# Squares of the weights moved behind the exponential, the last influence moved to the front of its window, and twice as many unread products an iteration on TensorE

## The diff under test

It does several things at once. On ScalarE the four square sums of a unit no longer have a drain each; one drain follows all four, and an Identity with a bias of 1e-36 replaces the guard that GpSimd took as a maximum. The squares of the weights stand behind the exponential of the same iteration, those of W1 one iteration earlier, that of the biases at i = 2. On TensorE an iteration has ten unread products where it had five: one ahead of the influence, two ahead of the directions' transposes, four within the logits (these for the units up to the sixth), three ahead of the trajectory. The last trajectory comes ahead of the transposes of its iteration, and the unread products between the phases are 12, 14 and 6 in place of 16, 18 and 10. The sums of the weights' squares are multiplied ahead of influence 4, into another bank. On VectorE the last unit's influence stands at the head of its window, and one W2 piece of the low split moves from ahead of the last routing window to behind the table.

```diff
@@ -336,10 +337,6 @@
                 pool.wait_ge(s["sumsq"], u + 1)
                 if u >= 2:
                     pool.wait_ge(s["mags"], u - 1)
-                if u >= 1:
-                    pool.wait_ge(s["rmag"], u)
-                pool.tensor_scalar(guarded[:, :], sumsq_in[u % 2][:, :], 1e-36, None, ALU.max).then_inc(s["guarded"], 1)
-                pool.wait_ge(s["guarded"], u + 1)
                 pool.tensor_tensor(rmag[u % 2][:, :], guarded[:, :], half[:, 0:NT], ALU.pow).then_inc(s["rmag"], 1)
             def std_roots(u):
...
@@ -418,9 +415,15 @@
             pe.transpose(log_ps[:, 128:128 + G], gdn[:, :], ident[0:G, 0:G]).then_inc(s["guideT_ps"], 1)
             def infl(u):
+                if u >= 1:
+                    spin(nT_ps[:, :], 1)
                 pe.wait_ge(s["ET"], u + 1)
                 if u >= 1:
                     pe.wait_ge(s["V"], u)
+                if u == 4:
+                    pe.wait_ge(s["sums"], 6)
+                    pe.wait_ge(s["gains"], 1)
+                    pe.matmul(sums_ps, ones[:, :], sums[:, :], start=True, stop=True).then_inc(s["sums_ps"], 1)
                 for k in range(NT):
                     m = pe.matmul(tile_of(infl_ps, k), ET[u % 2][:, k * P:(k + 1) * P], gdz[:, :], start=True, stop=True)
                 m.then_inc(s["infl_ps"], 1)
...
@@ -436,7 +439,7 @@
             def nT_(u):
                 if u >= 1:
                     pe.wait_ge(s["nT_sb"], u)
-                    spin(nT_ps[:, :], 1)
+                    spin(nT_ps[:, :], 2)
                 pe.wait_ge(s["n"], u + 1)
                 for k in range(NT):
                     m = pe.transpose(nT_ps[:, k * P:(k + 1) * P], N[u % 2][:, k, :], ident)
@@ -445,7 +448,7 @@
             def traj(u):
                 if u >= 1:
                     pe.wait_ge(s["nT_sb"], min(u + 2, NU))
-                    spin(nT_ps[:, :], 2)
+                    spin(nT_ps[:, :], 3)
                     pe.wait_ge(s["y"], u)
                 pe.wait_ge(s["V"], u + 1)
                 for k in range(NT):
...
@@ -465,7 +468,7 @@
                     pe.wait_ge(s["slots"], u)
                 pe.wait_ge(s["nT_sb"], min(u + 4, NU))
                 for k in range(NT):
-                    if k in (0, 2) and u < NU - 2:
+                    if k in (0, 1, 2, 3) and u < NU - 2:
                         spin(nT_ps[:, :], 1)
                     m = pe.matmul(log_ps[:, k * E:(k + 1) * E], xT[:, k * P:(k + 1) * P], Wr[:, :], start=True, stop=True)
                 m.then_inc(s["logits_ps"], 1)
...
@@ -494,39 +495,35 @@
             for i in range(0, NU + 4):
                 if i == NU:
                     pe.wait_ge(s["nT_sb"], NU)
-                if NU <= i < NU + 3:
-                    spin(nT_ps[:, :], 3)
                 if i < NU:
                     nT_(i)
                 if i >= 4:
                     rank(i - 4)
+                if i == NU:
+                    traj(NU - 1)
                 if 3 <= i <= NU + 2:
                     xT_(i - 3)
                 if i < NU:
                     sims(i)
                 elif i < NU + 3:
-                    spin(nT_ps[:, :], 3)
+                    spin(nT_ps[:, :], 2)
                 if 3 <= i <= NU + 2:
                     logits(i - 3)
-                if 1 <= i <= NU:
+                if 1 <= i < NU:
                     traj(i - 1)
                 if i < NU:
                     infl(i)
-                if i == 4:
-
-                    pe.wait_ge(s["sums"], 6)
-                    pe.wait_ge(s["gains"], 1)
-                    pe.wait_ge(s["shifted"], 2)
-                    pe.matmul(sums_ps, ones[:, :], sums[:, :], start=True, stop=True).then_inc(s["sums_ps"], 1)
+                elif i < NU + 2:
+                    spin(nT_ps[:, :], 4)
             pe.wait_ge(s["counted"], NU)
             pe.matmul(log_ps[:, 300:300 + E], ones16[:, :], carry16[:, :], start=True, stop=True).then_inc(s["tot_ps"], 1)
-            spin(nT_ps[:, :], 16)
+            spin(nT_ps[:, :], 12)
             pe.wait_ge(s["table"], 1)
-            spin(nT_ps[:, :], 18)
+            spin(nT_ps[:, :], 14)
             pe.wait_ge(s["split_lo"], 1)
-            spin(nT_ps[:, :], 10)
+            spin(nT_ps[:, :], 6)
             def b_xT(count, k):
                 pe.wait_ge(every["xs"], blocks(count(0), k))
...
@@ -589,9 +586,11 @@
             def sumsq(u):
                 act.wait_ge(s["diff"], u + 1)
                 for k in range(NT):
-                    a = act.activation(sq[:, :], Dd[u % 3][:, k // 2, k % 2, :], ACT.Square, accum_out=sumsq_in[u % 2][:, k:k + 1])
-                    act.drain()
-                act.nop().then_inc(s["sumsq"], 1)
+                    act.activation(sq[:, k, :], Dd[u % 3][:, k // 2, k % 2, :], ACT.Square, accum_out=sumsq_in[u % 2][:, k:k + 1])
+                act.drain()
+                if u >= 1:
+                    act.wait_ge(s["rmag"], u)
+                act.activation(guarded[:, :], sumsq_in[u % 2][:, :], ACT.Identity, bias=tiny[:, 0:1]).then_inc(s["sumsq"], 1)
             def tanh(u):
                 act.wait_ge(s["mags"], u + 1)
...
@@ -671,19 +670,23 @@
                     sumsq(i + 1)
                 if i in (NU - 1, NU):
                     weights_hi(i - NU + 1)
-                if 1 <= i < 3:
-                    squares(W1, 2 * i - 2)
-                    squares(W1, 2 * i - 1)
-                if 3 <= i < 5:
-                    if i == 3:
-                        squares_bias()
-                    squares(W2, 2 * i - 6)
-                    squares(W2, 2 * i - 5)
                 if i == 0:
                     tanh(1)
                 if 0 <= i < NU:
                     et(i)
+                if 0 < i < 2:
+                    squares(W1, 2)
+                    squares(W1, 3)
+                if i == 2:
+                    squares_bias()
+                if 3 <= i < 5:
+                    squares(W2, 2 * i - 6)
+                    squares(W2, 2 * i - 5)
+                if 0 <= i < NU:
                     np_(i)
+                if i == 0:
+                    squares(W1, 0)
+                    squares(W1, 1)
                 if i != 0 and i + 1 < NU:
                     tanh(i + 1)
...
@@ -781,6 +784,23 @@
                     if k == NT - 1:
                         a.then_inc(s["V"], 1)
+                def weight_sums():
+                    dve.wait_ge(s["infl_ps"], v + 1)
+                    for h in range(2):
+                        a = dve.reciprocal(sv[:, ZI, 2 * h:2 * h + 2].unsqueeze(2), pair(infl_ps[h])[:, :, D:D + 1])
+                    a.then_inc(s["zi"], 1)
+
+                def quotients():
+                    dve.wait_ge(s["zi"], v + 1)
+                    tt(sv[:, Q, :], sv[:, ZI, :], sv[:, MT, :], ALU.mult).then_inc(s["q"], 1)
+
+                def influences():
+                    quotients()
+                    dve.wait_ge(s["q"], v + 1)
+                    dve.wait_ge(s["np"], v + 1)
+                    for k in range(NT):
+                        influence(k)
+
                 def trajectory(k):
                     a = stt(Y[y % 2][:, k, :], tile_of(traj_ps, k)[:, 0:D], sy[:, SS, k:k + 1], X[:, 2 * y + k // 2, k % 2, :], ALU.mult, ALU.add)
                     if k % 2:
@@ -791,18 +811,18 @@
                     if k == NT - 1:
                         a.then_inc(s["n"], 1)
-                if i == 5:
-                    scales(0)
+                if i == NU:
+                    weight_sums()
+                    influences()
                 if do_y:
                     dve.wait_ge(s["traj_ps"], y + 1)
                     for h in range(2):
                         a = ts(sy[:, WI, 2 * h:2 * h + 2].unsqueeze(2), pair(traj_ps[h])[:, :, D:D + 1], EPS_WSUM, None, ALU.max)
                     a.then_inc(s["wsum"], 1)
-                if do_v:
...
@@ -1022,8 +1044,11 @@
                 window(i)
                 if 8 <= i <= 9:
                     split_bias(i - 8)
-                if i in LO_AT:
-                    split_lo(LO_AT.index(i))
+                if i == 9:
+                    split_lo1(0)
+                    split_lo2(0)
+                if i == 10:
+                    split_lo1(1)
             dve.wait_ge(s["tot_ps"], 1)
             dve.tensor_copy(tot[:, :], log_ps[:, 300:300 + E])
@@ -1053,8 +1078,10 @@
             dve.drain()
             ts(blk_row[:, 0:NB], blk[:, 2, :], float(PADROW), None, ALU.min)
             dve.drain().then_inc(s["table"], 1)
-            for q in range(len(LO_AT), E // 2):
-                split_lo(q)
+            split_lo2(1)
+            for q in range(2, E // 2):
+                split_lo1(q)
+                split_lo2(q)
             dve.drain().then_inc(s["split_lo"], 1)
             def b_xl(count, k):
...
```

More of the change, by code:

```diff
@@ L101, in build @@
         epsc = sb("epsc", [P, 1])
+        tiny = sb("tiny", [P, 1])
         warm = sb("warm", [P, 2])
@@ L125, in build @@
         Dd = [sb(f"Dd{i}", [P, 2, 2, D]) for i in range(3)]
```

(24 more changed lines are left out.)

## What the kernel has to compute

```python
d = x[:, 1:] - x[:, :-1]                       # windows of the last 8 differences
n = d / |d|                                    # the direction, 0 where |d| <= 1e-6
w = pos_weights * tanh(2 * |d|)
infl = softmax(2 * cos(n, guide)) @ guide      # 64 guide rows
traj = sum_window((0.6 * n + 0.4 * infl) * w) / sum_window(w)
x1 = layernorm(x + traj)
e = argmax(softmax(x1 @ Wr + br)); gate = max of it    # 8 experts
h = relu((layernorm(x1) * ln_g + ln_b) @ W1[e] + b1[e])
out = layernorm(x1 + gate * (h @ W2[e] + b2[e]))
```

## The kernel as it stood

| | |
|---|---|
| measured time | 204.98 us median of 3 (204.69 to 209.55) |
| profiled execution | 206.08 us, its span 204.3 us, mean granted TensorE clock 0.921 |
| PE / DVE / ACT / POOL busy | 77% / 77% / 74% / 58% of the span |
| 68 to 78 us | PE busy 9.61 us, DVE 8.20, ACT 8.52, POOL 8.34; granted clock 1.00 |
| 88 to 98 us | PE busy 6.11 us, DVE 7.50, ACT 6.74, POOL 8.37; granted clock 0.60 |
| 98 to 108 us | PE busy 6.70 us, DVE 9.02, ACT 1.49, POOL 7.09; granted clock 0.55 |
| first transpose of an expert block (L534) | 113.6 us |

### One profiled run, no edit

The page is one execution under the profiler, slowest core; times in us unless marked ns, Lnnn a source line. Parts: engine busy times, 40 slices in busy tenths (PEclk is TensorE's granted clock), DMA queues, the critical chain, the costliest instruction groups (busy, mean ns, idle before and its releaser), DMA issues.

```text
span 204.3 us, 5576 instructions
## 1 busy us (share of the span) xinstructions
PE 157.1 (77%) x1489; PEld 121.4 (59%) x1489; DVE 156.3 (77%) x780; ACT 150.6 (74%) x444; POOL 119.1 (58%) x207
## 2 busy tenths in 40 slices
PE   0067979789988899748199788998998997999400
PEld 0015637666675767525034578987987986998300
DVE  2363287866899897986987189999999999899900
ACT  2358969888968698649020789999999999898520
POOL 4422231605887887787770402777778778687660
PEclk9999999967999999985559999999999999999965
DMA  5999491000101011011151302222222222211000
GB/s 138 329 381 261 109 296 45 3 0 0 43 18 40 28 40 42 27 41 40 53 162 45 74 20 53 55 67 77 59 77 71 64 81 66 68 41 30 28 11 0
DMA packets 16416, 15.75 MB, mean 77 GB/s; under 512 B 2810, under 2 KB 13142, under 8 KB 16386
## 3 DMA queue, kind: packets, MB, share of 16 engines
q1 hardware_dynamic: 13458, 10.83, 19.2%
q0 software_dynamic: 2272, 4.27, 6.4%
q10 hardware_dynamic: 656, 0.30, 0.5%
HBM read 10.52 MB, written 5.33 MB: 78 GB/s over the span
## 4 chain that ended last, share of the span: by engine, by line
PE 42%; DVE 14%; ACT 13%; POOL 12%; issue 9%; DMA 3%; ACTq 2%; SPq 1%; POOLq 1%; DVEq 0%
POOL rows L367 8%; PE bank L573 8%; PE bank L414 6%; POOL rstd L348 4%; DVE hl L1068 3%; DMA XN<-in_attn_embeddings 3%; PE bank L559 3%; PE bank L561 3%; PE bank L562 3%; PE bank L576 3%; PE bank L563 3%; PE bank L453 3%; ACT R L624 2%; PE bank L425 2%; PE bank L479 2%
## 5 line engine op out<-in xcount | busy, mean ns | idle before, releaser
L402 POOL DMA_INDIRECT out<-OUT,tok x39 | 40.5, 1038 | 26.0 <-issue 25.1
L367 POOL DMA_INDIRECT rows<-R,place x32 | 33.0, 1030 | 9.3 <-issue 8.8
L573 PE MATMUL bank<-W2hl,hh 128*128 x156 | 32.5, 273 | 4.9 <-issue 3.0
L559 PE MATMUL bank<-sel,bias 96*128 96x128 bf16 x156 | 34.4, 220 | 0.0
L561 PE MATMUL bank<-xh,W1h 128*128 128x128 f16 x156 | 34.0, 218 | 0.0
L563 PE MATMUL bank<-xh,W1l 128*128 128x128 f16 x156 | 34.0, 218 | 0.0
L562 PE MATMUL bank<-xl,W1h 128*128 128x128 f16 x156 | 33.9, 217 | 0.0
L414 PE MATMUL bank<-ones 128*128 128x512 bf16 x95 | 30.2, 431 | 0.0
L1068 DVE SCALAR_TENSOR_TENSOR hl<-bank,hh 128x512 f16<-128x512 f32 x39 | 27.0, 691 | 2.5 <-ACT hh L726 2.3
L576 PE MATMUL bank<-W2hl,hl 128*128 x156 | 27.9, 219 | 0.0
L726 ACT ACTIVATE hh<-bank 128x512 f16<-128x512 f32 x39 | 23.3, 597 | 3.3 <-PE bank L563 2.3
(11 more groups left out here) (169 smaller groups left out, 474.7 us busy)
## 6 DMA issues: line engine op xcount, KB each, us to landing
XR<-rows SPq DMA_DIRECT2D x39, 66.0 KB, 1.9
W<-in_ffn_W SPq DMA_DIRECT2D x1, 2048.0 KB, 11.8
X<-in_attn_embeddings SPq DMA_DIRECT2D x2, 512.0 KB, 9.0
X<-in_attn_embeddings SPq DMA_DIRECT2D x1, 768.0 KB
out<-OUT,tok POOLq DMA_INDIRECT x39
XN<-in_attn_embeddings SPq DMA_DIRECT2D x2, 256.0 KB, 8.4
rows<-R,place POOLq DMA_INDIRECT x32, 2.4
C<-in_constants SPq DMA_DIRECT2D x1, 428.0 KB, 5.3
```

Of the source, the lines that this page charges most:

```text
L367: pool.indirect_dma_start(out=rows[:, :], out_offset=bass.IndirectOffsetOnAxis(ap=place[u][:, k:k + 1], axis=0), in_=R[u][:, k, :], in_off ...
L402: pool.indirect_dma_start(out=out[:, :], out_offset=bass.IndirectOffsetOnAxis(ap=tok[k][:, 0:1], axis=0), in_=OUT[k][:, :], in_offset=None ...
L559: pe.matmul(h, bias3[:, c * P:(c + 1) * P], sel, start=True, stop=False)
L573: pe.matmul(y[:, 0:2 * D], hh[k][:, c * P:(c + 1) * P], w, start=c == 0, stop=False)
```

## Timing with the edit

New time over old: 1.0278, so slower.

The changed kernel takes 211.27 us (median of 10 runs, 209.16 to 213.03); the kernel before, timed beside it, 204.94 us. The ratio is 1.0278 with a 95% interval of 1.023 to 1.0326: slower by 2.8%, or 5.7 us. The profiled execution took 212.27 us, its span 210.5 us, at a mean granted TensorE clock of 0.903.

The account below looks back on a forecast made before the run. Limits: ScalarE's chain (35-57 us), GpSimd's scatters alternating with the TensorE-VectorE loop (57-90 us), TensorE's unread products between phases. Savings 1.8 + 1.5 + 0.5 - 0.2 = 3.6 us gave 201.4 us, range 198.3 to 204.6 us.

Parts of the forecast that it names:

- the sum: Whole kernel: savings of 1.8 + 1.5 + 0.5 - 0.2 = 3.6 us, giving 201.4 us.
- The fear of the doubled products: TensorE the limit mid-kernel: five products cost 1.07 us in five iterations, 5.4 us, 206.4 us; slower by over 2%: 0.07.
- the 1 us that the sum counts as gained on GpSimd: From 57 to 90 us: GpSimd loses a guard of 0.23 us in each unit, 1 us gained.
- 0.3 us in each of four iterations: From 57 to 90 us: loss from five more TensorE products, some standing ahead of the influence and the trajectory.
- seven to nine tenths busy: TensorE from 57 to 90 us: its busy share; added products falling into waits cost nothing.
- ScalarE's gain: Three drains fewer from 35 to 57 us, 1.5 us; W1's squares filling idle time in the first windows, 0.5 us.
- the earlier squares of W1: First windows: they fill ScalarE's idle time but delay the second copy of the directions; 0.5 us gained.
- 1.5 + 0.5 - 0.2 = 1.8 us: Before the change of phase: ScalarE's drains, W1's squares moved forward, and the net loss from 57 to 90 us.
- The change of phase: Between the phases: 12 of 44 unread products go and a 1.20 us split piece moves behind the table; 1.8 us saved.
- near 112 us: Between the phases: row load or split plus six products of about 0.21 us ends last, instead of 113.6 to 113.9.

## Afterwards

### Why the prediction was wrong

It forecast 201.4 us, between 198.3 and 204.6 us, and gave 0.07 to a slowdown of over 2%. The kernel took 211.27 us against 204.94 us, a ratio of 1.0278 (1.023 to 1.0326).

**The main cause was missing from the sum.** The change puts the last trajectory on TensorE ahead of the transposes and logits of unit 5. The trajectory may only begin when VectorE has read the trajectory of the unit before it out of the same PSUM banks (the step that forms Y of unit 6). So TensorE stood 2.49 us, ran the trajectory in 3.43 us instead of 2.02 us because the granted clock had fallen from 1.00 to 0.50 meanwhile, and reached the transposes of unit 5 at 84.8 us instead of 78.9 us. VectorE waited 4.48 us for that unit's logits, and the routing of units 5 to 7 and all behind it moved by about 5 us. With only this trajectory put back behind the logits the changed kernel took 207.44 us, a ratio of 1.0132 in place of 1.0278: 3.0 us less. The other way round, the kernel before took 206.51 us (1.005) with the last influence moved forward and 210.61 us (1.0266) with the early trajectory as well, 4.4 us more. The step of the prediction that failed is this one: it named neither the place nor its wait. It priced the instructions that were added and taken away and the moves of the squares and of the split, and put the moved trajectory and the moved influence at nothing, without a reason. How much of the 3.0 to 4.4 us is the wait and how much the lower clock behind it was not tried apart.

The Trainium skill says in "TensorE: Matmul & The Clock Gate", section "Architectural detail: the array is 16× 32×32, not 1× 128×128", that ScalarE's and VectorE's queues are strictly first in, first out, and that TensorE's can pull weight loads ahead of products in flight. The trace agrees in that no product overtook another: TensorE's transposes of unit 5 had their input at 77.9 us (ScalarE's copies began at 76.25 us and took 1.64 us) and still began at 84.82 us, behind the trajectory.

**The influence at the head of its window is the smaller part of the order's cost.** It puts four influences, 1.13 us of VectorE's work, ahead of Y of unit 6. The prediction counted nothing for it. With the trajectory put back, putting the influence back too brought the roots of unit 7 forward by 1.6 us, net of a different start; the time fell from 207.44 to 206.94 us only. In the kernel before, the same move alone added 1.0 us between the roots of unit 5 and those of unit 7 in the trace and gave a ratio of 1.005 (0.994 to 1.016). So the traces show 1.0 and 1.6 us, and the cost in time stays open. (The roots of a unit are GpSimd's powers of -0.5 of its variances; they are used here as marks of how far a kernel has come.)

**The fear of the doubled products was out of size.** The way to a slower kernel that was named, five more products of 0.21 us in each of five iterations on a TensorE that is the limit there, would have cost 5.4 us. (Its 206.4 us leaves out the 1 us that the sum counts as gained on GpSimd; with it the same terms give 205.6 us.) With five products an iteration again the changed kernel took 211.59 us, no less than with ten. In the traces the five products cost 0.7 us from the roots of unit 1 to those of unit 6 (43.4 us with ten, 42.7 us with five), where the sum had 0.3 us in each of four iterations, 1.2 us. TensorE looked seven to nine tenths busy, yet most of the 1.07 us an iteration ran in time that was idle before or that some other engine was setting.

**ScalarE's gain was there and was given back.** For the three drains fewer and the filled idle time of the first windows the sum had 2.0 us. From the roots of unit 1 to those of unit 4 it took 29.0 us before (38.76 to 67.80) and 26.5 us after (39.95 to 66.46), a gain of 2.5 us. Of it 1.6 us lies between units 1 and 2, where the squares of the biases had stood for some 1.1 us in the chain that ended last, and which the prediction did not count as moved; the two intervals behind it gained 0.3 and 0.6 us, and what the drains and what GpSimd's missing guard gave in them was not tried apart. But the earlier squares of W1 did not gain 0.5 us: ScalarE's second copy of the directions began at 20.36 us instead of 19.40 us, and unit 0's roots came 1.3 us later (31.1 to 32.2 us in the five kernels with these squares moved, 28.8 to 30.3 us in the three without). And a lead arriving at unit 4 was partly lost in unit 5: the interval from roots to roots grew from 6.76 to 7.75 us, as GpSimd, which had run back to back, now waited 1.01 us for VectorE's variances; with five products an iteration it was 7.08 us and the wait 0.44 us. Of all this 0.35 us was left at 74 us, where the prediction had 1.5 + 0.5 - 0.2 = 1.8 us. Even that is within the spread of the start: the roots of unit 5 began at 74.03 to 74.90 us in the five kernels with these parts of the change, and at 74.56 and 73.34 us in two without.

**The change of phase gained half of what was forecast.** The sum had 1.8 us for the twelve products fewer and the split piece moved behind the table. It took the end to be the split plus six products of 0.21 us, "near 112 us"; but from the split's end at 111.3 us six products reach to 112.5 us, which is 1.2 us before the first transposes at 113.77 us, not 1.8 us. Measured from the start of the split piece that stands ahead of the last routing window to the first transposes, it took 15.3 us before (98.48 to 113.77) and 14.4 us after (104.41 to 118.79): 0.9 us. So what ends last there was named rightly, the split and the six products, and the term was mis-sized. The six products began after 2.48 us in which TensorE was idle, with the granted clock at 1.00 from 116 to 118 us and 0.65 from 118 to 120 us, and the blocks from 119 to 124 us ran at 0.50 where the kernel before had 1.00. From the first transposes to the end it took 91.7 us in place of 90.5 us. In three other kernels with the same six products behind a wait of 3.0 us that stretch took 89.9 to 90.6 us, so the loss there belongs to this execution more than to the change. With the old number of products between the phases it was 90.2 us, and the time stayed at 211.74 us.

**What stays open.** With trajectory and influence both back at their old places, and all else of the change kept, the kernel took 206.94 us, a ratio of 1.0091 (1.002 to 1.0162) to the kernel before, where the forecast was a gain. Its trace has the first transposes at 114.69 us instead of 113.77 us: unit 7's roots are 0.4 us later, the split ends 0.9 us later (112.2 instead of 111.3 us), and the six products behind it took 2.58 us at the lower level of the clock, against 1.47 us with the trajectory alone put back. From there to the end it is 0.6 us faster (89.9 against 90.5 us). So the two traces differ by 0.3 us in all and do not show where the 0.9% comes from. The change of phase was not tried by itself, and neither was the early trajectory without the influence at the head of its window.

### What to carry to other kernels

Before moving a step forward in an engine's program, list every wait it carries, those for its output buffer to come free as well as those for its inputs, find when each ends in the trace, and price all the work that now stands behind it. Here the input of the last trajectory was ready at 79.8 us, but its output banks came free at 81.5 us, and 4.5 us of VectorE's time hung on the transposes behind. Work that is added into idle time can be nearly free (five products an iteration: 0.7 us in the traces, no difference in the time), while work that is only moved can cost 3 to 4 us; a busy share tells neither.

### What the runs showed of the hardware

TensorE's granted clock fell soon after its work stopped: its last unread product ended at 79.1 us, and the window from 80 to 82 us already has a mean of 0.76, the next 0.50; busy with the trajectory, it is at 0.89 from 84 to 86 us. So a wait of 2.49 us was enough to have the 2.02 us trajectory take 3.43 us. Behind the same wait of 2.49 us in the kernel with the old number of products between the phases it took 2.71 us. With the trajectory put back TensorE waited 1.91 us, until 81.93 us, and the windows from 82 to 86 us had 0.58 and 0.57. The Trainium skill, in "TensorE: Matmul & The Clock Gate", section "Part 1: The HAM clock gate (the "warmup" mystery)", has the throttled state as the default, released by activity; these windows agree.

How long the lower level lasts can differ between kernels that do nearly the same. At the same change of phase the six products took 1.61 us in the changed kernel, after 2.48 us without work, and the blocks then ran at 0.50 from 119 to 124 us. In the kernel with trajectory and influence both put back they took 2.58 us, after 2.99 us without work, and the granted clock was back at 1.00 in the window from 116 to 118 us. With the trajectory alone put back, after 2.99 us as well, they took 1.47 us, at 1.00 throughout.
